# First attention: reciprocals of the softmax sums spread over the partitions by a transfer from memory instead of by products, and the normalising one unit later

## The edit

The 0/1 matrix, the split of the reciprocals into two f16 parts, the bank and the products that spread them are gone. After the reciprocals, the 64x32 values (8 KB for each half batch) are written to memory, and a transfer issued by ScalarE's queue reads them back to all 128 partitions (1 MB in SBUF), after the last exponential of unit 7 (first half) or of unit 3 of the next batch (second half). VectorE normalises with both operands from SBUF, one unit later than before; the reciprocals are called one unit earlier. The projection of a half is cut into three parts instead of four.

```diff
-HEADS = (0, 4, 7, 10, 16), (0, 4, 8, 12, 16)
+HEADS = (0, 5, 10, 16), (0, 4, 10, 16)
...
+    rec_all = sb("rec_all", [P, 2, UNITS * S], FP32)
...
+        def rec_to_dram(b, half):
+            sp.wait_ge(rec_ready[half], b + 1)
+            if b:
+                sp.wait_ge(rec_moved[half], 16 * b)
+            sp.dma_start(recs_dram[half:half + 1, :].rearrange("a (p n) -> (a p) n", p=64),
+                         rec[64 * half:64 * half + 64, :]).then_inc(rec_out[half], 16)
...
+        def move_rec(b, half):
+
+            act.wait_ge(rec_out[half], 16 * (b + 1))
+            if b:
+                act.wait_ge(o_ready, UNITS * (b - 1) + 4 * half + 4)
+            act.dma_start(rec_all[:, half, :], recs_dram[half:half + 1, :].to_broadcast([P, UNITS * S])
+                          ).then_inc(rec_moved[half], 16)
...
+                if u == 7 and attends:
+                    move_rec(b, 0)
+                if u == 3 and is_in(b, 1, B + 1):
+                    move_rec(b - 1, 1)
...
         def reciprocals(b, half):
             rows = slice(64 * half, 64 * half + 64)
             dve.wait_ge(den_moved[half], at(b, 16, 16))
-            chain.link(d.reciprocal(rec[rows, :], den[rows, :]))
-            if past(b, 1):
-
-                dve.wait_ge(rec_moved[half], at(b, 32, 0))
-            chain.link(d.tensor_copy(r_parts[rows, 0, :], rec[rows, :]))
-            d.tensor_tensor(r_parts[rows, 1, :], rec[rows, :], r_parts[rows, 0, :], ALU.subtract
-                            ).then_inc(rec_ready[half], 1)
+            if b:
+                dve.wait_ge(rec_out[half], 16 * b)
+            d.reciprocal(rec[rows, :], den[rows, :]).then_inc(rec_ready[half], 1)
 
         def normalise(b, par, k):
-            dve.wait_ge(bc_full, at(b, UNITS, k + 1))
             if k % 4 == 0:
+                dve.wait_ge(rec_moved[k // 4], 16 * (b + 1))
                 dve.wait_ge(num_ready, at(b, UNITS, k + 4))
...
             d.tensor_tensor(o[:, :, 64 * c:64 * c + 64].rearrange("p h (k s j) -> p k s h j", k=2, s=2)[:, :, k % 2, :, :],
-                            aux[:, :].rearrange("p (k h j) -> p k h j", k=2, h=H0),
+                            rec_all[:, k // 4, 512 * (k % 4):512 * (k % 4) + 512].rearrange(
+                                "p (k h j) -> p k h j", k=2, h=H0),
                             num[:, par, 2 * k:2 * k + 2, :].rearrange("p k (h j) -> p k h j", h=H0),
                             ALU.mult).then_inc(o_ready, 1)
...
-                if before:
-                    normalise(b - 1, 1 - n, u)
+                if u == 0 and second:
+                    normalise(b - 2, n, UNITS - 1)
+                if u and before:
+                    normalise(b - 1, 1 - n, u - 1)
...
-                if u == 2 and before:
+                if u == 1 and before:
                     reciprocals(b - 1, 1)
-                if u == 6 and attends:
+                if u == 5 and attends:
                     reciprocals(b, 0)
...
-        def broadcast(b, par, k):
-
-            if k % 4 == 0:
-                pe.wait_ge(rec_moved[k // 4], at(b, 32, 32))
...
-            if past(b, 1) or k >= 1:
-                pe.wait_ge(o_ready, at(b, UNITS, k))
-            for i in range(2):
-                last = t.matmul(aux[:, S * i:S * i + S], select[:, (2 * k + i) % UNITS, :], r_row[:, par, k // 4, :],
-                                start=True, stop=True)
-            last.then_inc(bc_full, 1)
...
-                if before:
-                    broadcast(b - 1, 1 - n, u)
...
-                if u < 4:
-                    if second:
-                        project_out(b - 2, u + 4)
-                elif u > 4:
-                    if before:
-                        project_out(b - 1, u - 4)
+                if 1 <= u < 4 and second:
+                    project_out(b - 2, 1, u - 1)
+                if u > 4 and before:
+                    project_out(b - 1, 0, u - 5)
...
-                if u == 4 and before:
-                    project_out(b - 1, 0)
```

More of the change, by code:

```diff
@@ L125, in attention0 @@
     u_out = sb("u_out", [P, H0, D], FP32)
-    select = sb("select", [P, UNITS, P], BF16)
     mask = sb("mask", [P, UNITS], FP32)
@@ L143, in attention0 @@
     m_neg = sb("m_neg", [NK, 2, S], F16)
-    den, rec, r_parts = sb("den", [P, 32], FP32), sb("rec", [P, 32], FP32), sb("r_parts", [P, 2, 32], F16)
-    r_row = sb("r_row", [P, 2, 2, S], F16)
+    den, rec = sb("den", [P, 32], FP32), sb("rec", [P, 32], FP32)
+    rec_all = sb("rec_all", [P, 2, UNITS * S], FP32)
     wr = sb("wr", [P, E], FP32)
@@ L164, in attention0 @@
     rows_dram = nc.dram_tensor("rows0", (2 * S, 2 * D), F16, kind="Internal").ap()
+    recs_dram = nc.dram_tensor("recs0", (2, UNITS * S), FP32, kind="Internal").ap()
     banks = [ctx.enter_context(nc.psum_tensor(f"bank0{i}", [P, 512], FP32)) for i in range(8)]
-    work, scores, wide, aux, proj, route = banks[0:2], banks[2:4], *banks[4:8]
+    work, scores, wide, proj, route = banks[0:2], banks[2:4], banks[4], *banks[6:8]
     g_banks, u_banks = banks[2:6], banks[6:8]
@@ L183, in attention0 @@
     m_moved = [sem("m_moved_a"), sem("m_moved_b")]
-    den_moved, rec_done, rec_ready, rec_moved = (
-        [sem(f"{n}_{half}") for half in "ab"] for n in ("den_moved", "rec_done", "rec_ready", "rec_moved"))
-    bc_full, o_ready = sem("bc_full"), sem("o_ready")
+    den_moved, rec_ready, rec_out, rec_moved = (
+        [sem(f"{n}_{half}") for half in "ab"] for n in ("den_moved", "rec_ready", "rec_out", "rec_moved"))
+    o_ready = sem("o_ready")
     proj_full, x_updated = sem("proj_full"), sem("x_updated")
@@ L332, in body @@
             if before:
-                move_rec(b - 1, 1 - n, 1)
+                rec_to_dram(b - 1, 1)
             if follows:
@@ L341, in body @@
                 move_den(b, n, 0)
+                rec_to_dram(b, 0)
             if is_in(b, -1, B - 1):
                 move_m(b + 1, 1 - n)
-            if is_in(b, 0, B):
-                move_rec(b, n, 0)
         rows_to_dram(0, 0)
@@ L399, in _ @@
         pool.sem_inc(consts_ready, 1)
[L400 to L405, removed]
         def late_constants():
@@ L915, in weigh, with project_out @@
             last.then_inc(pv_full, 1)
-        def broadcast(b, par, k):
-            if k % 4 == 0:
-                pe.wait_ge(rec_moved[k // 4], at(b, 32, 32))
-            if fixed(b) and b == 0 and k == 0:
-                pe.wait_ge(consts_ready, 3)
-            if past(b, 1) or k >= 1:
-                pe.wait_ge(o_ready, at(b, UNITS, k))
-            for i in range(2):
-                last = t.matmul(aux[:, S * i:S * i + S], select[:, (2 * k + i) % UNITS, :], r_row[:, par, k // 4, :],
-                                start=True, stop=True)
-            last.then_inc(bc_full, 1)
[L930 to L938, removed]
+        def project_out(b, tile, part):
+            first, end = HEADS[tile][part:part + 2]
+            if part == 0:
+                if tile == 0 and past(b, 1):
+                    pe.wait_ge(x_updated, at(b, 1, 0))
+                if b == 0:
+                    pe.wait_ge(u_ready, 4)
                 pe.wait_ge(o_ready, at(b, UNITS, 4 + 4 * tile))
```

## What the kernel has to compute

```python
scores = jnp.einsum('bqhd,bkhd->bhqk', q, k) * scaling + mask[None, None]
attn = jax.nn.softmax(scores.astype(jnp.float32), axis=-1).astype(q.dtype)
out = jnp.einsum('bhqk,bkhd->bqhd', attn, v).reshape(B, S, H * Dh)
return out @ w_o
```

## The kernel as it stood

| | before |
|---|---|
| time, median of 3 runs | 1109.87 us (1106.99 to 1110.35) |
| the profiled execution: its time, and its span | 1109.05 us, 1107.4 us |
| TensorE busy, of the span | 934.8 us (84%) |
| VectorE | 823.1 us (74%) |
| ScalarE | 682.9 us (62%) |
| GpSimd | 495.2 us (45%) |
| the selecting products (L926), 90 to 465 us | x204, mean 273 ns |
| the normalising (L666), whole span | x128, 87.5 us, mean 683 ns |
| GpSimd's subtraction (L425), whole span | x128, 148.1 us, mean 1157 ns |
| bytes moved by the DMA engines | 65.39 MB |

### Its profile

How to read it: one execution, slowest core, us unless ns; L and a number is a source line. 1 busy time by engine, 2 the same in 40 slices (tenths; PEclk the granted TensorE clock), 3 DMA queues, 4 the chain that set the end, 5 groups by cost and what they waited for, 6 DMA issues and landing times. The chain is left out here.

```text
span 1107.4 us, 25286 instructions
## 1 busy us (share of the span) xinstructions
PE 934.8 (84%) x9152; PEld 701.2 (63%) x9152; DVE 823.1 (74%) x1905; ACT 682.9 (62%) x1320; POOL 495.2 (45%) x610
## 2 busy tenths in 40 slices
PE   4888999999999899995158998892499999999787
PEld 3577899888888888984035665562145555555455
DVE  4676688888888878776147767773589888987396
ACT  3576667676666666751046666662167777777586
POOL 4353444655555564654511010013777677750142
PEclk9799999999999999997579999997569999999999
DMA  8242233222222122201232332111111111110012
GB/s 188 53 106 53 72 80 80 55 53 55 55 48 58 41 60 48 63 12 45 60 91 81 118 104 76 53 30 38 52 50 54 48 50 48 46 42 18 1 22 56
DMA packets 104613, 65.39 MB, mean 59 GB/s; under 512 B 17715, under 2 KB 100116, under 8 KB 104496
## 3 DMA queue, kind: packets, MB, share of 16 engines
q1 hardware_dynamic: 88128, 45.46, 16.6%
q0 software_dynamic: 5760, 13.02, 4.1%
q10 hardware_dynamic: 10608, 5.37, 1.7%
HBM read 29.43 MB, written 18.87 MB: 44 GB/s over the span
## 5 line engine op out<-in xcount | busy, mean ns | idle before, releaser
L425 POOL TENSOR_TENSOR prob_l<-prob,prob_h 128x512 f16<-128x512 f32 x128 | 148.1, 1157 | 209.3 <-ACT prob_h L501 168.1
L1634 ACT ACTIVATE prob<-bank 128x512 f32<-128x512 f32 x256 | 148.4, 610 | 54.6 <-PE bank L1838 54.6
L1723 DVE TENSOR_REDUCE stat<-bank 128x2 f32<-128x512 f32 x256 | 164.1, 684 | 15.7 <-PE bank L1848 13.7
L498 ACT ACTIVATE prob<-bank,mask 128x512 f32<-128x512 f32 x128 | 88.1, 688 | 82.9 <-PE bank L896 79.5
L941 PE MATMUL bank<-u_out,o 128*128 128x128 f32 x1024 | 135.7, 276 | 0.0
L632 DVE TENSOR_TENSOR q<-bank,q 128x512 f16<-128x512 f32 x128 | 87.8, 688 | 60.7 <-ACT q L489 60.6
L941 PEld LDWEIGHTS bank<-u_out,o 128*128 128x128 f32 x1024 | 124.2, 192 | 1.3
L896 PE MATMUL bank<-q,xk 128*128 128x256 f16 x768 | 105.5, 274 | 5.6 <-DMA q<-m_neg 5.6
L1133 POOL DMA_DIRECT2D expert_out<-y x24 | 17.9, 745 | 180.2 <-ACT y L1200 180.2
L1266 DVE TENSOR_TENSOR hidden<-bank,gate 128x512 f32<-128x512 f32 (+1 forms) x96 | 56.3, 600 | 55.3 <-ACT gate L1183 55.1
L666 DVE TENSOR_TENSOR o<-bank,num 128x512 f32<-128x512 f32 x128 | 87.5, 683 | 8.7 <-PE bank L926 8.0
(11 more groups left out here) (231 smaller groups left out, 2522.9 us busy)
## 6 DMA issues: line engine op xcount, KB each, us to landing
comb<-xs SPq DMA_DIRECT2D x128, 64.0 KB, 2.1
comb<-rows SPq DMA_DIRECT2D x128, 64.0 KB, 2.3
slots<-zeros ACTq DMA_DIRECT2D x5, 1024.0 KB, 6.0
x_raw<-slots SPq DMA_DIRECT2D x7, 640.0 KB, 5.3
w_raw<-in_w SPq DMA_DIRECT2D x8, 512.0 KB, 3.5
expert_out<-y POOLq DMA_DIRECT2D x16, 256.0 KB, 3.3
rows<-xs SPq DMA_DIRECT2D x64, 32.0 KB
w_raw<-in_w SPq DMA_DIRECT2D x32, 64.0 KB, 3.4
```

The costliest lines, as they stand in the source:

```text
L425: g.tensor_tensor(prob_l[:, u % 2, :], prob[:, u % 2, :], prob_h[:, u % 2, :], ALU.subtract).then_inc(low_ready, 1)
L498: s.activation(prob[:, u % 2, :], scores[u % 2][:, :], ACT.Exp, bias=mask[:, u:u + 1], scale=SM0)
L1634: s.activation(prob[:, h % (2 * PG1), :], scores[n % 3][:, :], ACT.Exp, scale=SM1).then_inc(prob_ready, 1)
L1723: d.tensor_reduce(stat[:, j % 2, h % PG1, h // PG1, :], bank_of("max", j, h)[:, :].rearrange("p (t k) -> p t k", t=2), AX.X, ALU.max).then ...
```

## Expected

TensorE was taken to set the pace of the first attention (426.56 of 455 us busy). Of 28 us saved, 14 go to waits and 2 to transfers, 12 us net: 1098 us, range 1083 to 1116 in 8 cases of 10.

## Measured

Change in run time: +2.0%.

The changed kernel takes 1132.24 us (median of four runs, 1125.18 to 1135.57) against 1109.80 us before (four runs, 1106.99 to 1110.35). The ratio is 1.0198, 95% interval 1.016 to 1.0237: slower by 2.0%, or 22 us. The profiled execution was the fastest of the four; it took 1125.18 us with a span of 1123.6 us, 16.2 us over the span before. The other 7 us between it and the median are in no trace.

A forecast was written before the change was run, and what follows sets the result against it.

The forecast's parts named there:

- The products of TensorE, 28 us: First attention: dropping the selecting products, 0.22 us for each of 128 pairs, frees 28 us of TensorE.
- VectorE's busy time of 431 us: First attention: 366 us, less 12 for the reciprocals' split, plus 77 blocked, about as much as TensorE's 427.
- 14 of the 28 us: First attention: half of TensorE's gain was expected to be given back to new waits on VectorE.
- The collision of the normalising: Each unit: normalising from SBUF and GpSimd's subtraction exclude each other; VectorE pays 0.6 us a unit, 77 us blocked.
- a sign of the lock: A 128x4 VectorE operation at 257.13 beside GpSimd's subtraction lasted 0.72 us, ending within 0.02 us of it.
- The transfers, 2 us: First attention: 32 transfers of 1 MB, 6.0 us each, mostly hide behind about two units (7 us); 2 us lost.
- The way to the other side: First attention: VectorE blocked 0.9 us every unit sets the stage at 469 us, so 1124 us; slower had chance 0.19.

## Review

### Why the prediction was wrong

It named 1098 us, faster, with 1083 to 1116 us as range; the kernel takes 1132 us.

**The products of TensorE, 28 us.** The removal was worth 16 us, not 28, even with nothing put in their place: with the products alone left out the kernel took 1094.4 us against 1110.6. TensorE's waits for VectorE took up much of the rest: its weight loads for queries and maxima waited 24 us between 90 and 465 us, before 14. This term was sized by TensorE's time, though it works only where TensorE sets the pace. The sum that followed also set VectorE's busy time of 431 us beside 455 - 28, and 455 us is the length of the stage; TensorE's busy time in it was 427 us.

**The step that failed: the new order was given no term.** The prediction said that 14 of the 28 us would go back to waits on VectorE because of the blocked normalising, and left the projection out of its sum. The change also takes the projection of each half out of units 0 and 4 and puts its heads into units 1 to 3 and 5 to 7. That is the main cause of the slowdown: with the products gone, moving the projection alone took the kernel from 1094.4 to 1112.6 us, 18.2 us, and cancelled the whole gain. With the products kept, the same move cost 9 us (1119.7 against 1110.6). In steady batches the kernel that has only the products' removal and this move needs 61.5 us for two batches, the changed kernel 61.4, the kernel before 58.5: the pace of the changed kernel is reached without its transfers, without its normalising one unit later, and without an operand in SBUF.

That the pace is so nearly equal is in part chance. With the products gone and the projection moved, TensorE's clock fell to its lower level for 3.4 us in unit 6 of each of the odd batches 7 to 13. In batch 5, with the same order and the same wait but full clock, that unit took 5.81 us instead of 7.38. So 1.6 of the 4.3 us that the move adds to two batches (57.2 to 61.5) go with the clock, and 1.6 of the 2.9 us that it adds with the products kept (58.5 to 61.4, unit 6 there 6.34 and 7.97 us), both estimates from these units. The changed kernel ran at full clock from batch 1 on and lost instead what its normalising from SBUF costs.

The rest of the move's price, at full clock, is waiting for VectorE, by the lengths of units. The second half batch, moved within units 0 to 3, costs 1.3 us for two batches: unit 0 lost four heads and became only 0.1 to 0.3 us shorter, unit 2 got three and became 0.65 us longer (here and below with the products gone). The first half, moved within units 4 to 7, costs 3.0 us, the clock's 1.6 among them: unit 4 lost four heads and 1.0 us, which units 5 and 6 more than take back, as TensorE waits there for the maxima, by its weight loads up to 2.2 us at a time. One thing that makes VectorE late there is in the traces: its small scaling of the variance (128x2) now falls beside GpSimd's subtraction of unit 5 and lasts 1186 ns instead of 191 in the mean of thirteen, 13 us in all (in the changed kernel 942 ns); a 128x4 operation of the same kind got shorter in turn, 170 ns instead of 586, eight times. How much of the loss this small operation makes is open. It need not cost anything: it lasted 1168 ns in batches 2 and 3 too, and these took 27.0 and 28.0 us against 28.7 and 29.3 in the old order. The loss sets in with batches 4 (28.7 against 28.0 us) and 5 (30.1 against 29.0), when the routing of the first sequences joins VectorE's list. No run undoes the small operation alone, or one half of the move alone.

**The collision of the normalising.** Mechanism right, size wrong. The term was 0.6 us of blocking per unit, 77 us on VectorE; measured were 827 - 683 = 144 ns per operation, 18 us, and 113 ns per subtraction on GpSimd, 14 us. Giving the normalising an operand in PSUM again removed both and took the changed kernel from 1132.2 to 1129.1 us only; TensorE's clock fell seven times in that run, so the collision costs more than these 3 us, by the batches at full clock (60.2 us for two against 61.4) some 10 us, an estimate. Put into the kernel before, the collision cost 12 us. The same subtraction also collided with a two-column operation that the change never touched; the prediction read one of its kind in the earlier trace rows as a sign of the lock and put no price on it. The Trainium skill, "SBUF — State Buffer", section "Who interferes with whom", counts `tensor_scalar` among the operations that can contend with GpSimd, and says that whichever issues first keeps the other out for its whole length. The trace agrees where the subtraction starts first (251.96 us, 1.16 us long; the 128x2 operation from 251.98 us on, 1.17 us long); in the changed kernel such operations begin 0.28 and 0.02 us ahead of the subtraction by their records and still end with it, so the recorded starts don't tell there which was first.

**The transfers, 2 us.** Right for the steady part: with 32 KB instead of 1 MB each, two batches took the same 61.4 us. Too small for the end: the last half batch has nothing to hide behind, and from the last exponential to the last residual it took 27.4 us instead of 19.7, of which 5.8 go with the size of the transfer. In all the smaller transfers took 7.5 us off. The lower clock that followed TensorE's wait of 7.5 us is in the 27.4 us too: the last 32 products of the projection took 6.4 us, the 32 before them 3.8. The prediction hid each transfer behind two units of work and never asked what it costs at the end of the stage, where no units are left.

**The way to the other side.** The prediction's strongest rival named 1124 us, by a VectorE blocked 0.9 us in every unit. The side was right and the reason wrong: the normalising was blocked 0.14 us in a unit, and that the number lies only 8 us off is luck.

The sum by runs: 1110.6, -16.1 for the products, +18.2 for the projection's place, +16.4 for the rest of the order and the transfers, +3.2 for the collision gives 1132.2. Of the 16.4, the traces place 8.1 at the end of the attention (25.9 against 17.8 us from last exponential to last residual). The rest lies, by the profiled executions, before batch 6; in the run that carries this term TensorE's clock fell four times there, so part of it is clock. In the changed kernel itself the traces show it cleaner: its profiled execution is 14.0 us behind that with only the products gone and the projection moved, 5.8 of them before batch 6, 9.6 at the end and next to nothing between, and 1.2 come back after the attention. Of the 5.8, 2.9 are unit 6 of the first batch (6.81 against 3.89 us), where the reciprocals, called one unit earlier, make VectorE wait for the transfer of the sums and TensorE for the maximum behind them, after which its clock falls (0.57 from 60 to 63 us):

```profile
58.82 0.34 DVE L654 RECIPROCAL rec<-den 64x32 f32<-64x32 f32 x1 [2.84 <-DMA den<-num]
...
59.76 0.59 PE L885 MATMUL bank<-ident,stat 128*16 128x128 f32 x2 [2.51 <-DVE stat L639]
```

How the other 3 us are shared between the reciprocals, the normalising and the transfers stays open. So does what the other three runs of the changed kernel lost, of which only the fastest was profiled.

### What to carry to other kernels

When a change removes work from the busiest engine of a pipeline with fixed program order, write down for every unit what filler the engine loses and gains; work that moves out of a unit where the engine waits anyway (unit 0: four heads gone, 0.1 to 0.3 us gained) and into one where it doesn't (unit 2: three heads more, 0.65 us lost) is paid in full, and time gained in one unit is lost again if the next one waits for another engine. List all operations of an engine that can be shut out by a neighbour, the smallest too, since a shift of 1 us in the phase can turn 0.2 us into 1.2. Read the granted clock of every run before comparing paces. A latency that hides in the middle of a stage is paid in full at its last item: read the last batch by itself.

### What was unexpected of the hardware

TensorE's granted clock, 1.00 throughout 60 to 480 us before, fell in stretches when the changed kernel read its operand from PSUM. Busy time by engine of that run, with granted clock, DMA share and GB/s at the end of the row:

```profile
300.00:303.00 3.00, 1.31 (x13) 1.04 (x12) 2.90 (x6) 0.28 (x1) 1.04 (x1) 1.00 0.08 25
303.00:306.00 3.00, 2.93 (x17) 2.29 (x14) 1.87 (x6) 1.89 (x5) 0.00 (x1) 0.58 0.28 57
```

TensorE was busy 1.31 of 3 us, and in the next 3 us its clock averaged 0.58, near the lower level of 1.2 GHz against 2.4, and it got through 17 products. In the kernel with the products gone and the new projection the same happens in unit 6 of four odd batches; batch 7 by stretches:

```profile
254.00:257.00 3.00, 1.05 (x13) 0.85 (x12) 2.86 (x15) 1.26 (x2) 2.21 (x3) 1.00 0.18 48
257.00:260.00 3.00, 3.00 (x17) 2.66 (x16) 2.15 (x6) 0.60 (x1) 0.98 (x1) 0.50 0.07 22
```

TensorE had stood 1.95 us for a maximum before 256.10, and then five heads of the projection took twice as long; the first row below is from batch 5, where TensorE stood as long and the clock stayed full:

```profile
197.00 1.28 PE L942 MATMUL bank<-u_out,o 128*128 128x128 f32 x10
...
256.99 2.34 PE L942 MATMUL bank<-u_out,o 128*128 128x128 f32 x10
```

Waits that an order makes can so be paid twice, and the traces give the second price, by the same unit of one kernel in a batch with the drop and in one without: 7.38 against 5.81 us here, 7.97 against 6.34 with the products kept, 7.39 against 6.01 with the changed kernel's operand in PSUM, 1.4 to 1.6 us each time. The kernel before, and that with the products gone in the old order, had no such drop between 60 and 480 us; in the latter TensorE stood 1.47 us at the same place.
